# Four k-tiles of the first batch tile in half passes, the other twelve in 512 columns

**Profiler page.** One profiled execution on the slowest core, in us unless ns is written; L12 is line 12 of the kernel. 1 busy time (PEld: TensorE's weight loads), 2 busy tenths in 40 slices (PEclk: granted clock), 3 DMA queues, 4 the chain that ended last, 5 costly groups with the idle time before them and its releaser, 6 DMA issues.

```text
span 486.2 us, 7369 instructions
## 1 busy us (share of the span) xinstructions
PE 480.1 (99%) x2360; PEld 405.8 (83%) x2360; DVE 342.5 (70%) x592; ACT 167.5 (34%) x291; POOL 159.9 (33%) x154
## 2 busy tenths in 40 slices
PE   9999999999999999999999999999999999999996
PEld 9899988888888888888888888888888888888885
DVE  2787799799768985799889625833785484542576
ACT  4652733242113222353324223322433373342321
POOL 4583699964443344677970000000000000000000
PEclk9999999999999999999999999999999999999999
DMA  8999737600690049523920391087022000000000
GB/s 216 331 265 279 215 84 187 180 0 2 140 207 0 0 110 275 158 84 102 272 40 1 81 232 35 0 178 167 0 61 112 16 1 1 0 0 0 1 1 2
DMA packets 31636, 49.06 MB, mean 101 GB/s; under 512 B 2764, under 2 KB 11128, under 8 KB 31608
## 3 DMA queue, kind: packets, MB, share of 16 engines
q1 hardware_dynamic: 20368, 31.94, 25.9%
q10 hardware_dynamic: 11240, 16.78, 14.5%
HBM read 48.70 MB, written 0.01 MB: 100 GB/s over the span
## 4 chain that ended last, share of the span: by engine, by line
PE 93%; DMA 2%; SPq 2%; DVE 2%; ACT 1%; issue 0%; DVEq 0%; ACTq 0%
PE ps L547 29%; PE ps L548 29%; PE ps L549 29%; PE ps L573 3%; PE ps L574 3%; DMA h<-in_L_rec_W_dram 2%; SPq L271 1%; SPq L248 1%; DVE sum_in L958 0%; PE ps L625 0%; DVE st L900 0%; ACT x_raw L533 0%; DVE w_hl L768 0%; PE ps L659 0%; ACT w_hl L408 0%
## 5 line engine op out<-in xcount | busy, mean ns | idle before, releaser
L547 PE MATMUL ps<-x_hl,w_hl 128*128 128x512 f32 (+1 forms) x576 | 211.1, 366 | 1.3 <-POOL x_hl L380 1.2
L548 PE MATMUL ps<-x_hl,w_hl 128*128 128x512 f32 (+1 forms) x576 | 210.5, 365 | 0.0
L549 PE MATMUL ps<-x_hl,w_hl 128*128 128x512 f32 (+1 forms) x576 | 210.4, 365 | 0.0
L547 PEld LDWEIGHTS ps<-x_hl,w_hl 128*128 128x128 f32 x576 | 108.6, 189 | 19.5 <-issue 1.8
L549 PEld LDWEIGHTS ps<-x_hl,w_hl 128*128 128x128 f32 x576 | 108.6, 189 | 17.5
L548 PEld LDWEIGHTS ps<-x_hl,w_hl 128*128 128x128 f32 x576 | 108.6, 189 | 17.3
L414 ACT CAST x_hl<-xT 128x512 fp32r<-128x512 f32 (+1 forms) x96 | 55.9, 585 | 149.4 <-PE ps L549 76.8
L731 DVE TENSOR_TENSOR x_hl<-xT,x_hl 128x512 fp32r<-128x512 f32 (+1 forms) x89 | 63.2, 711 | 47.0 <-ACT x_hl L414 45.2
L369 POOL TENSOR_TENSOR xT<-xT,x_hl 128x512 f32<-128x512 f32 x32 | 43.5, 1358 | 36.1 <-DVE x_hl L731 36.1
L363 POOL TENSOR_TENSOR w_hl<-h,w_hl 128x512 fp32r<-128x512 f32 x33 | 50.0, 1520 | 15.2 <-ACT w_hl L408 14.5
L414 ACT CAST x_hl<-h 128x512 fp32r<-128x512 f32 (+1 forms) x48 | 26.4, 550 | 81.8 <-PE ps L574 73.2
(11 more groups left out here) (106 smaller groups left out, 376.6 us busy)
## 6 DMA issues: line engine op xcount, KB each, us to landing
h<-in_L_rec_W_dram SPq DMA_DIRECT2D x48, 256.0 KB, 6.6
x_raw<-in_r_x_dram SPq DMA_DIRECT2D x12, 1024.0 KB, 10.1
x_raw<-in_r_x_dram ACTq DMA_DIRECT2D x12, 1024.0 KB, 16.2
x_raw<-in_r_x_dram SPq DMA_DIRECT2D x8, 256.0 KB, 9.1
x_raw<-in_r_x_dram ACTq DMA_DIRECT2D x8, 256.0 KB, 10.4
x_raw<-in_L_rec_W_dram SPq DMA_DIRECT2D x1, 2048.0 KB, 9.1
x_raw<-in_r_x_dram ACTq DMA_DIRECT2D x8, 128.0 KB, 8.0
x_raw<-in_r_x_dram SPq DMA_DIRECT2D x8, 128.0 KB, 9.0
```

Of the source, the lines that this page charges most:

```text
L547: pe.matmul(acc, w_hi_ap, x_hi_ap, start=start, stop=False)
L548: pe.matmul(acc, w_hi_ap, x_lo_ap, start=False, stop=False)
L549: return pe.matmul(acc, w_lo_ap, x_hi_ap, start=False, stop=stop)
```

**Starting point.**

| | before |
|---|---|
| median of 3 runs (lowest to highest) | 487.49 us (486.89 to 488.2) |
| the profiled execution's time | 487.89 us |
| its span, first to last instruction | 486.2 us |
| TensorE busy | 480.1 us (99%) |
| VectorE / ScalarE / GpSimd busy | 342.5 / 167.5 / 159.9 us |
| TensorE's share of the chain that ended last | 93% |
| mean granted TensorE clock | 1.000 of full speed |

**Task.**

```python
# x: (2048, 32, 64) fp32; W1: (2048, 1024); W2: (1024, 512); W3: (512, 64); Wc: (64 + 496, 1)
gram  = einsum('bnd,bmd->bnm', x, x)
pairs = gram[:, IU, JU]                     # the 496 pairs above the diagonal
h = batchnorm(relu(x.reshape(2048, 2048) @ W1 + b1), g1, beta1)   # statistics over the batch
h = batchnorm(relu(h @ W2 + b2), g2, beta2)
y = concatenate([h @ W3 + b3, pairs], axis=1) @ Wc + bc           # (2048, 1)
```

**Patch.** The first batch tile now does k-tiles 0 to 3 for columns 0 to 255, then the same four for columns 256 to 511, and then k-tiles 4 to 15 with 512 columns at once. x of this tile comes in five pieces (the two column halves of k-tiles 0 to 3, then three parts of four k-tiles), and SyncE and ScalarE issue their halves of a piece at the same step. GpSimd now subtracts all low parts of W1, and VectorE all low parts of x. The table for C is filled by VectorE, two rows in one instruction, where GpSimd did it a row at a time. x of the second batch tile is loaded in a left and a right half of columns. The warm-up has 15 matmuls where it had 22. The diff, cut to its core:

```diff
-HALVES = (slice(0, BLKS // 2), slice(BLKS // 2, BLKS))
-V_B = TILES + 1
+V_B = TILES
 V_END = V_B + TILES
 LAG = HL_SLOTS
-WARM_UP = 22
+WARM_UP = 15
 NC = NF * (NF - 1) // 2
-C_AT = KT - 6
-X_PART1_AT = 3
-X_PART2_AT = 8
-PAR_AT = 5
-WC_AT = 8
+HALF_K = HL_SLOTS
+HALVES = (slice(0, BLKS // 2), slice(BLKS // 2, BLKS))
+COLS = (slice(0, HB), slice(HB, NT))
+PARTS = tuple((k, k + 4) for k in range(0, KT, 4))
+PART_OF = [i for i, (lo, hi) in enumerate(PARTS) for _ in range(lo, hi)]
+W_WITH = {4: (5,), 5: (6,), 6: (7,), 7: (8,), 8: (9,), 9: (10,), 10: (11,), 11: (12,), 12: (13,), 13: (14, 15)}
+TURN_WITH = {4: (6, 7), 5: (8,), 6: (9,), 7: (10, 11), 8: (12, 13), 9: (14, 15)}
+FILL_WITH = {10: range(0, 16, 2), 11: range(16, NF - 1, 2)}
+C_SUM_AT, C_SPREAD_AT = 12, 13
+C_TURN_AT = KT - 4
+PAR_AT = KT - 7
+RELU_AT = 2
+LAST_PART_AT, X1_LEFT_AT, X1_RIGHT_AT = 6, 8, 10
...
-        def load_part(eng, half, part, quarters):
-
-            lo, hi = PARTS[part]
+        def load_part(eng, piece, quarters):
+
+            lo, hi = PARTS[max(piece - 1, 0)]
+            groups = HALVES[piece] if piece < 2 else slice(0, BLKS)
             wide = 32 * (hi - lo)
             for q in quarters:
-                eng.dma_start(x_raw[32 * q:32 * q + 32, HALVES[half], 32 * lo:32 * hi],
-                              x_v[0, :, HALVES[half], P * lo + q * wide:P * lo + (q + 1) * wide]
-                              ).then_inc(x_part[half][part], 16)
-
-        def load_x(eng, n, quarters, done, groups=slice(0, BLKS), cols=slice(0, NT)):
-
+                eng.dma_start(x_raw[32 * q:32 * q + 32, groups, 32 * lo:32 * hi],
+                              x_v[0, :, groups, P * lo + q * wide:P * lo + (q + 1) * wide]).then_inc(x_part[piece], 16)
...
             load_w1(0, 0)
-            load_part(sp, 0, 0, (0, 1))
-            for k in range(1, X_PART1_AT):
+            load_part(sp, 0, (0, 1))
+            for k in range(1, HALF_K):
                 load_w1(0, k)
-            load_part(sp, 0, 1, (0, 1))
-            for k in range(X_PART1_AT, X_PART2_AT):
+
+            sp.wait_ge(w_loaded[0], 16)
+            load_part(sp, 1, (0, 1))
+            load_w1(0, HALF_K)
+
+            sp.wait_ge(x_hi_a, 2)
+            load_part(sp, 2, (0, 1))
+            for k in range(HALF_K + 1, 2 * HALF_K):
                 load_w1(0, k)
-            load_part(sp, 0, 2, (0, 1))
-            for k in range(X_PART2_AT, KT):
+
+            sp.wait_ge(x_hi, 1)
+            load_part(sp, 3, (0, 1))
+            for k in range(2 * HALF_K, 3 * HALF_K):
                 load_w1(0, k)
-                if k == WC_AT:
-                    sp.dma_start(wc_pairs, Wc[HO:HO + NC, :].rearrange("a o -> o a").to_broadcast([P, NC])
-                                 ).then_inc(c_loaded, 16)
-            for part in range(len(PARTS)):
-                load_part(sp, 1, part, (0, 1))
-            for i, v in enumerate((b1, g1, beta1)):
-                sp.dma_start(par_rows[i * K2:(i + 1) * K2, :],
-                             v.rearrange("(m p) -> m p", p=P)).then_inc(par_loaded, 16)
-            for i, v in enumerate((b2, g2, beta2)):
-                sp.dma_start(par_rows[3 * K2 + i * M2:3 * K2 + (i + 1) * M2, :],
-                             v.rearrange("(m p) -> m p", p=P)).then_inc(par_loaded, 16)
-
-            reload_x(sp, 1, 1, (0, 1), x_first, HALVES[0])
+
+            sp.wait_ge(x_hi, LAST_PART_AT + 1)
+            load_part(sp, 4, (0, 1))
+            for k in range(3 * HALF_K, KT):
+                load_w1(0, k)
+            sp.dma_start(wc_pairs, Wc[HO:HO + NC, :].rearrange("a o -> o a").to_broadcast([P, NC])
+                         ).then_inc(c_loaded, 16)
+            load_parameters()
+
+            sp.wait_ge(turned, KT // 2)
+            sp.wait_ge(x_hi, X1_LEFT_AT + 1)
+            load_x(sp, 1, (0, 1), x_left, LEFT)
             load_w1(1, 0)
             load_w1(1, 1)
-            sp.wait_ge(turned, KT + KT // 2)
-            load_x(sp, 1, (0, 1), x_left, HALVES[1], LEFT)
-            sp.wait_ge(turned, 2 * KT)
-            load_x(sp, 1, (0, 1), x_loaded, HALVES[1], RIGHT)
+
+            sp.wait_ge(turned, KT)
+            sp.wait_ge(x_hi, X1_RIGHT_AT + 1)
+            load_x(sp, 1, (0, 1), x_loaded, RIGHT)
             load_w1(1, 2)
             load_w1(1, 3)
 
             sp.wait_ge(c_split, 2)
+            sp.wait_ge(par_turned, 1)
             for k in range(TILES, KT):
                 load_w1(1, k)
-            reload_x(sp, TILES - 1, TILES - 2, (0, 1))
-            reload_x(sp, TILES, TILES - 1, (0, 1))
+            with sp.Fori(2, TILES) as n:
...
-            lo_of_w1(0, 0)
-            for k in range(1, KT):
-
-                pool.wait_ge(x_lo, k)
-                pool.wait_ge(x_hi, k + 1)
-                if k >= HL_SLOTS:
-                    pool.wait_ge(pe_steps, k - HL_SLOTS + 1)
-                pool.tensor_tensor(x_hl[:, k % HL_SLOTS, 1, 0:HB], turned_slot(True, k)[:, 0:HB],
-                                   x_hl[:, k % HL_SLOTS, 0, 0:HB].bitcast(FP32), ALU.subtract).then_inc(x_lo, 1)
-            fill_c()
+            for k in range(KT):
+                lo_of_w1(0, k)
...
+            def hi_of_half(half, k, ready, done):
+                act.wait_ge(ready, k + 1)
+                act.copy(x_hl[:, k, 0, COLS[half]], turned_slot(True, k)[:, COLS[half]]).then_inc(done, 1)
...
-            for k in range(KT):
-                hi_of_w1(0, k)
-                if k in (0, 2):
-                    load_part(act, 0, 1 + k // 2, (2, 3))
-                if X_HALF1_AT <= k < X_HALF1_AT + len(PARTS):
-                    load_part(act, 1, k - X_HALF1_AT, (2, 3))
-                hi_of_x(0, k, True, slice(0, HB), first=True)
-            reload_x(act, 1, 1, (2, 3), x_first, HALVES[0])
-            for k in range(KT):
-                hi_of_x(1, k, True, slice(HB, NT))
-                if k == LEFT_AT:
-                    act.wait_ge(turned, KT + KT // 2)
-                    load_x(act, 1, (2, 3), x_left, HALVES[1], LEFT)
-                if k == KT // 2:
-                    act.wait_ge(turned, 2 * KT)
-                    load_x(act, 1, (2, 3), x_loaded, HALVES[1], RIGHT)
-                if k == KT - 2:
-                    act.wait_ge(c_built, 2)
-                    act.copy(c_hl[:, 0, :], c_full[:, :, :].rearrange("p j e -> p (j e)")).then_inc(c_split, 1)
-            for k in range(W_AHEAD):
+            hi_of_w1(0, 0)
+            load_part(act, 1, (2, 3))
+            for k in range(HALF_K):
+                hi_of_half(0, k, turned_a, x_hi_a)
+                if k == 1:
+                    load_part(act, 2, (2, 3))
+                if k + 1 < HALF_K:
+                    hi_of_w1(0, k + 1)
+            for k in range(HALF_K):
+                hi_of_half(1, k, turned, x_hi)
+                if k == 0:
+                    load_part(act, 3, (2, 3))
+                if k == HALF_K - 2:
+                    hi_of_w1(0, HALF_K)
+            for k in range(HALF_K, KT):
+                hi_of_x(0, k, True)
+                if k == LAST_PART_AT:
+                    load_part(act, 4, (2, 3))
+                if k == X1_LEFT_AT:
+                    act.wait_ge(turned, KT // 2)
+                    load_x(act, 1, (2, 3), x_left, LEFT)
+                if k == X1_RIGHT_AT:
+                    act.wait_ge(turned, KT)
+                    load_x(act, 1, (2, 3), x_loaded, RIGHT)
+                for w in W_WITH.get(k, ()):
+                    hi_of_w1(0, w)
+                if k >= KT - 2:
+                    hi_of_w1(1, k - KT + 2)
+            act.wait_ge(c_built, 2)
+            act.copy(c_hl[:, 0, :], c_full[:, :, :].rearrange("p j e -> p (j e)")).then_inc(c_split, 1)
+            for k in range(2, W_AHEAD):
...
-            def tile1(v, pairs=None, cols=slice(0, NT), weights=None, reuse_banks=True, turn_constants=False):
-
-                for k in range(KT):
-                    hi, lo = x_hl[:, k % HL_SLOTS, 0, cols], x_hl[:, k % HL_SLOTS, 1, cols]
+            def half_tile(cols, hi_ready, lo_ready, done, first, weights=None):
+
+                for k in range(HALF_K):
+                    pe.wait_ge(hi_ready, k + 1)
+                    pe.wait_ge(lo_ready, k + 1)
+                    if weights is not None:
+                        pe.wait_ge(w_hi, weights * KT + k + 1)
+                        pe.wait_ge(w_lo, weights * KT + k + 1)
+                    for m in range(MT):
+                        wc = slice(m * P, (m + 1) * P)
+                        mm = three(ps[m][:, cols], w_hl[:, k, 0, wc], w_hl[:, k, 1, wc],
+                                   x_hl[:, k, 0, cols], x_hl[:, k, 1, cols], first and k == 0, False)
+                    mm.then_inc(done, 1)
+
+            def tile1(v, pairs=None, weights=None, k_from=0, turn_constants=False):
+
+                for k in range(k_from, KT):
...
-            tile1(0, cols=slice(0, HB), weights=0, reuse_banks=False)
-
-            tile1(1, cols=slice(HB, NT), reuse_banks=False, turn_constants=True)
```

(164 more changed lines are left out.)

77 lines of the change are left out of this document (31 added, 46 removed).

**After the run.** The kernel now needs 1.1% more time.

The changed kernel takes 492.48 us (median of 4 runs, 491.88 to 495.24), the kernel before beside it 487.85 us (486.89 to 488.59): 1.0112 times as long, 95% interval 1.0088 to 1.0135, so 4.6 us slower. The profiled execution took 492.23 us, its span is 490.5 us (486.2 before).

What follows compares the result with a forecast made beforehand. TensorE was taken to bound the kernel where the change acts: savings of 1.8 + 3.1 + 0.4 = 5.3 us, less 1.5 us of new waits, gave a gain of 3.8 us to 483.7 us, 8 in 10 between 481.7 and 486.1.

Steps and rivals of the forecast that it cites:

- Cheaper matmuls, 1.8 us saved: First batch tile on TensorE: 96 matmuls of 256 columns and 144 of 512 take 43.9 us, not 45.7: 1.8 us less.
- Most of 3.1 us of old waits for operands would go: First batch tile: TensorE asks for a k-tile only every 2.7 us, so most of 3.1 us of waits should go.
- New waits of 1.5 us, in the four short steps of 256 columns: First tile's short steps: GpSimd's W1 low parts, late x for VectorE, then 1 MB needed near 17 us; 1.5 us lost.
- A start 0.4 us earlier: Head of the kernel: the shorter warm-up lets the first matmul go about 0.4 us earlier, first x landing at 6.33.
- The rest moves forward as a block: The rest of the program: bound by TensorE, it moves forward as a block, keeping the gain of 3.8 us.
- The way to a slower time that was named: First tile: 1 MB part lands late, k-tile 4 begins after 25 us, not 19.5; about 489.5 us; chance of slower 0.06.

**Why the prediction was wrong.**

The prediction was a gain of 3.8 us to 483.7 us. Measured is a loss of 4.6 us, 492.48 for 487.85.

**The main cause.** In the changed kernel the first batch tile's matmuls are cheaper (43.9 us of them for 45.7), but TensorE loses 8.5 us in it to waits and to a lower clock, where it lost 3.1 us before. The largest piece is one stop of 4.4 us, near 38 to 43 us, before a tiny transpose of parameters, and 1.7 us of lower clock behind it. SyncE issued their last piece at 28.4 us, as the last load of the first tile, and it landed at 42.6 us, while the DMA engines were full (about 285 GB/s from 20 to 50 us) and the load of the next tile's x was already running beside it: with that x cut to a sixteenth, the transpose ran at 39.0 us without a wait. In the kernel before this piece was issued at 26.5 us, hardly earlier, but TensorE asked for it only at 42.1 us and did not wait; now it asks at 38.5 us.

But this stop is only the first of several gates that stand close behind each other, and removing one alone is not told from nothing: beside the kernel before, such kernels took 1.0077 to 1.0119 times as long, the changed one 1.0112, with intervals that overlap. With the parameters early the stop moved one k-tile on, to the table for C (4.2 us; 493.5 us in all). With parameters and Wc early the kernel took 493.9 us, with the next x cut alone 491.6 us, with early constants, later transposes and an earlier table 492.2 us. Of the changed kernel's versions only one ran through, from 14 us on: constants early, transposes later, the table earlier, the right half of the next x issued by SyncE alone, and 2.0 MB of that half left out. Its second tile began at 54.8 us (56.9 before, 61.1 in the changed kernel) and it took 486.6 us; the same kernel with the whole x took 498.1 us. So the change turned a first tile in which TensorE had no wait after 24.7 us into one that is paced by what arrives, and by engines that take their work in order. The next x did not bind the kernel before: 1.8 MB of it left out there changed nothing (487.35 for 487.53 us). None of these versions that loads everything was faster than the kernel before.

Point by point:

- *Cheaper matmuls, 1.8 us saved.* Right: 0.119 us for 256 columns and 0.226 for 512 held after the change as well, and the 256-column part took 11.9 us for 11.4 predicted.
- *Most of 3.1 us of old waits for operands would go.* The step that failed, together with the next: 8.5 us of waits and lower clock were measured in the tile, where this sum leaves 1.5. The argument was that TensorE asks for a k-tile only every 2.7 us and so gives the engines time. They have the time; they do not use it, because VectorE stood at transposes of x parts that landed at 24.7 and 33.7 us with needed low parts in line behind them (0.6 and 1.35 us of TensorE), and ScalarE stood 8.0 us, until 37.8 us, with a load to issue that had to wait for the last transpose.
- *New waits of 1.5 us, in the four short steps of 256 columns.* Mis-sized and misplaced: 0.5 us there, some 8 us behind them, the lower clock included. The prediction followed the data to k-tile 4, which began at 20.0 us for 19.5 foreseen, and stopped. It had no term for the parameters, for Wc and for the table: TensorE now asks for the parameters 3.6 us earlier, the diff moves Wc from 10.1 to 25.7 us in SyncE's queue, and it puts the table into VectorE's line, ahead of low parts that TensorE needs.
- *A start 0.4 us earlier.* None: 8.13 us for 8.11. The shorter warm-up ended in time, but the first x landed at 6.69 us and not 6.33.
- *The rest moves forward as a block.* Right as a mechanism, with the other sign: 429.4 us behind the first tile in both kernels. But that did not mean that an earlier end could be used. With early constants, late transposes and an early table the first tile ended at 56.2 us, and the next x and W1 landed near 55 us with almost 4 us of work on them to come: the second tile started at 58.9 us.
- *The way to a slower time that was named*, the 1 MB of x for k-tiles 4 to 7 so late behind the weights that k-tile 4 began after 25 us, did not occur: that part landed at 16.9 us. A loss came all the same, from places that were not named.

**The table beside GpSimd.** The change gives VectorE the multiplications that fill C's table. The last eight of them take 0.76 us where GpSimd rests (in the changed kernel) and 5.2 us, one of them 1.28 us, where it subtracts (with the next x cut, or the constants early); in the changed kernel it is the first eight that run beside it, in 3.7 us (1.03 us where they ran before its subtractions began, with the next x cut). The Trainium skill, SBUF — State Buffer, section "SBUF: two separate sides", says that a VectorE instruction with two SBUF inputs and a GpSimd instruction that reads SBUF exclude each other for a whole instruction. The runs agree: the longest multiplication lasts as long as one of GpSimd's subtractions (1.29 us alone).

**What stays open.** How much of the late arrival is due to smaller packets was not tried. By 20 us the changed kernel had moved 4.77 MB in 6,563 packets, the one before 5.26 MB in 5,138; by 52 us it was 13.83 and 13.94 MB. The Trainium skill, DMA: Bandwidth & Descriptors, section "Why small descriptors are slow (HBM only)", gives each packet a fixed cost; the traces go the same way, but no run here changes the packets alone.

**What to carry to other kernels.**

When an engine is 99% busy and a change makes its work cheaper, list for every later consumer in its program when its operand lands and which engine, in order, must pass what before it: the gain ends at the first of these that is late, and the next inputs' landing is one of them. A load that was late without harm becomes a gate when its consumer moves ahead: here the parameters were issued at nearly the same time in both kernels, and only the changed one waited. A stop of TensorE can cost more than its length, because the matmuls behind it may run at the lower clock. If one fix only moves a wait by one step and keeps its size, look for the stream of arrivals behind it before fixing the next.

**What the runs showed of the hardware that was not expected.**

- The clock: after the stop of 4 us the granted clock was 0.50 (1.2 GHz) from 44 to 46 us, 512-column matmuls came 0.427 us apart and not 0.227, and a k-tile of twelve took 1.7 us longer. In six of the other kernels it fell to 0.50 within or behind stops of 2.3 to 5.5 us, and in a seventh within one of 10.4 us. Behind another stop of 2.7 us, with the constants early, it did not: the granted clock was 1.00 from 52 to 60 us.
- A transfer of 2 KB issued at 28.4 us was waited for until 42.6 us, 14 us later, with the queues full; Wc's 248 KB, issued at 25.7 us, took 15.8 us.
- VectorE's small multiplications of two operands: the same group of eight took 5.2 us beside GpSimd's subtractions and 0.76 us without them.
- The right half of the next x, issued from 38.1 us on through SyncE's queue alone, landed at 61.5 us; issued from 37.4 us on through both queues, at 55.5 us. The last of its issues ended at 45.8 us and at 39.7 us: the 6 us were lost there already.
